# Modulation columns computed as rows, later inversion of sums, and a re-spaced second quarter in a fused transformer block

### Which function is being tuned?

```python
mod = (silu(c) @ wmod).reshape(8, 6, 1, -1)
sa, ca, ga, sb, cb, gb = (mod[:, i] for i in range(6))
ga = (2 * (ga >= 0) - 1) * maximum(abs(ga), 0.25)          # gb likewise
h = layernorm(x) * (1 + ca) + sa                            # x: 8 x 2048 x 1024
q, k, v = (heads(h @ W.T + b) for W, b in ...)              # 16 heads of 64
sim = q @ k.T + rel_emb[bucket(i - j)] * scale              # causal
x = x + ga * ((softmax(sim) @ v) @ Wo.T + bo)
h = layernorm(x) * (1 + cb) + sb
s = 127 / max(max(abs(h), -1), 1e-5)
hq = clip(round(h * s), -128, 127) / s                      # row-wise rounding to integers
x = x + gb * (hq @ (ternary * weight_scale).T + bias)       # ternary unpacked from 2-bit codes
```

### Which lines change?

Eight blocks of the modulation weights were the stationary side of products with two moving columns; now the activated vector is stationary and 256 columns of weights move, giving a row. ScalarE copies two blocks' row to one partition, and four tiny products (C1) turn it into columns. Loads of row tiles 2 and 3 move behind the fifth weight block, and the second bias table's writing and loading come later. In the first quarter the inversion is called for at 4 steps instead of 3 after the pair. In the second quarter's plan statistics, norms, unpacking, loads and key projections change places, and lags of the feed-forward behind the projection shrink. Rounding to integers of row tiles 8 to 11 goes from ScalarE to VectorE.

```diff
-INVERT = (3, 4, 6, 8)
+INVERT = (4, 4, 6, 8)
...
-BEHIND = {1: (("Z2", 3), ("H2", 8), ("AM", 10), ("QZ", 13), ("B", 16), ("T2", 18)),
+BEHIND = {1: (("Z2", 3), ("H2", 7), ("AM", 9), ("QZ", 12), ("B", 14), ("T2", 15)),
...
-        groups += two("O", t2) + two("F", t0) + b[1] + two("O", t3) + two("F", t1) + two("F", t2) + b[2] + two("F", t3)
+        groups += two("O", t2) + two("F", t0) + b[1] + two("F", t1) + two("O", t3) + two("F", t2) + b[2] + two("F", t3)
...
-    before = [("L1", 0), ("L1", 1)] + _norms(0) + [("LB",), ("M1", 0), ("M1", 1), ("M1", 2), ("M1", 3)] + _columns(0)
-    before += [("L1", 2), ("L1", 3)] + _norms(1) + [("LE",), ("M1", 4), ("M1", 5)] + _columns(1) + [("M1", 6), ("M1", 7)]
+    before = [("L1", 0), ("L1", 1)] + _norms(0) + [("LB",), ("M1", 0), ("M1", 1), ("M1", 2), ("C1", 1), ("M1", 3)] + _columns(0)
+    before += [("L1", 2), ("L1", 3)] + _norms(1) + [("C1", 3), ("M1", 4), ("M1", 5), ("M1", 6)] + _columns(1) + [("C1", 5), ("M1", 7), ("C1", 7)]
...
-    seq = [k0[1], ("L1", 4), q0[1], ("L1", 5), k0[2], *_norms(2), q0[2], ("XL", 8), ("XL", 9), v[1], *_columns(2),
+    seq = [k0[1], ("LE",), ("L1", 4), q0[1], ("L1", 5), k0[2], *_norms(2), q0[2], ("XL", 8), ("XL", 9), v[1], *_columns(2),
...
-    seq = [v[16], *wof[0:2], v[17], mg[6], *wof[2:4], v[18], *wof[4:6], v[19], *wof[6:8], v[20], *wof[8:10],
-           v[21], *wof[10:12], v[22], *wof[12:14], mg[7], *wof[14:16], ("BO",), v[23], ("PK", 4), k2[0], ("PK", 5),
-           ("WB", 0), ("PK", 6), ("WB", 1), ("PK", 7), k2[1], ("FB",), ("PK", 0), ("X2", 0), ("X2", 1),
-           ("X2", 2), k2[2], ("PK", 1), ("L1", 12), k2[3], ("PK", 2), ("L1", 13), ("PK", 3), ("ON",),
-           *_norms(6), ("XL", 14), ("XL", 15)]
+    seq = [v[16], *wof[0:2], ("L1", 12), v[17], mg[6], *wof[2:4], ("L1", 13), v[18], *wof[4:6], v[19], *wof[6:8],
+           v[20], *_norms(6), *wof[8:10], ("XL", 14), ("XL", 15), v[21], *wof[10:12], v[22], *wof[12:14], mg[7],
+           *wof[14:16], ("BO",), v[23], ("PK", 4), k2[0], ("PK", 5), ("WB", 0), ("PK", 6), k2[1], ("WB", 1), ("PK", 7),
+           k2[2], ("X2", 0), ("X2", 1), ("X2", 2), ("PK", 0), k2[3], ("FB",), ("PK", 1)]
...
+    rest = rest[:PARTS] + [("PK", 2)] + rest[PARTS:2 * PARTS] + [("PK", 3), ("ON",)] + rest[2 * PARTS:]
...
-            def first_columns(j):
-                if j == 0:
-                    e.wait_ge(v_set, 5)
-                elif j == 4:
-
-                    e.wait_ge(v_set, 6)
-                e.wait_ge(l_wma[j], 16)
-                at = 512 - 512 * (j // 4)
-                for n in (2 * (j % 4), 2 * (j % 4) + 1):
-                    for c in range(NCH):
-                        m = e.matmul(p_o[:, at + 2 * n:at + 2 * n + 2], wma[j][:, c, 128 * (n % 2):128 * (n % 2) + 128],
-                                     csil2[:, c, :], start=(c == 0), stop=(c == NCH - 1))
-                m.then_inc(t_m1, 1)
+            def first_rows(j):
...
+                e.wait_ge(l_wma[j], 16)
+                at = first_at(j)
+                for c in range(NCH):
+                    m = e.matmul(p_o[0:2, at:at + 256], csil2[:, c, :], wma[j][:, c, :],
+                                 start=(c == 0), stop=(c == NCH - 1))
+                m.then_inc(t_m1, 1)
+            def first_columns(j):
+
+                e.wait_ge(a_m1, j // 2 + 1)
+                if j == 1:
+                    e.wait_ge(v_set, 14)
+                for n in range(4):
+                    at = 2 * (4 * (j // 2 % 2) + n) + (0 if j < 4 else 512)
+                    m = e.matmul(p_o[:, at:at + 2], srow[0:1, 128 * n + 512 * (j // 2 % 2):128 * n + 512 * (j // 2 % 2) + 128],
+                                 one2f[:], start=True, stop=True)
+                m.then_inc(t_c1, 1)
...
+            def integers(t):
+                e.wait_ge(v_sc, 3 * t + 2)
+                e.wait_ge(t_t2, t)
+                e.tensor_scalar(q16[:], h2[:, t % 2, :], srs[:, t % 2:t % 2 + 1], float(ROUND),
+                                ALU.mult, ALU.add).then_inc(v_q16, 1)
...
+            def out_first_rows(j):
...
+                e.activation(srow[:, 512 * (j // 2 % 2):512 * (j // 2 % 2) + 512], p_o[0:1, at:at + 512],
+                             AF.Identity, bias=F0, scale=F1).then_inc(a_m1, 1)
...
-                for t in {0: (0, 1), 2: (2, 3)}.get(j, ()):
+                for t in {0: (0, 1), 4: (2, 3)}.get(j, ()):
                     load_x(t)
...
             spread_table(0, slice(0, 4))
+            e.wait_ge(t_m1, 7)
             spread_table(1, slice(4, NH))
-            e.wait_ge(t_m1, 6)
```

More of the change, by code:

```diff
@@ L207, in _make_order @@
         order.append(item)
-        if item[0] == "M1" and item[1] % 4 == 3:
-            order.append(("out", item))
+        if item in (("C1", 3), ("C1", 7)):
+            order.append(("out", ("M1", item[1])))
         elif item[0] in PSUM_KINDS and item[0] != "T1":
@@ L216, in _make_order @@
             put_out(("T1", 1, 0))
-        if item == ("M1", 7):
+        if item == ("C1", 7):
             put_out(("T1", 0, 1))
@@ L366, in build_nc @@
         ssum = rows4[64:65, :, :]
+        srow = rows4[0:1, :, :].rearrange("p a b -> p (a b)")
         cAr = place("cAr", [1, D], BF16, at_rows)
@@ L385, in build_nc @@
         one2, _ = sb("one2", [1, 2], F32R)
+        one2f, _ = sb("one2f", [1, 2], F32)
         st6, _ = sb("st6", [128, 2, 2, 6], F32)
@@ L479, in build_nc @@
         t_mk, t_sd, t_rb = sem("t_mk"), sem("t_sd"), sem("t_rb")
+        t_c1, a_m1, v_q16 = sem("t_c1"), sem("a_m1"), sem("v_q16")
         v_set, a_sil, a_tau, v_m1, v_ht, v_k, v_q, a_v = (
@@ L493, in hT, with first_at, rounded_wait @@
             return hT1 if qc == 1 else hT0
+        def first_at(j):
+            return (256 * j + 512 * (j // 4)) % 1024
+        def rounded_wait(e, t):
+            if t // 4 == 2:
+                e.wait_ge(v_q16, t - 7)
+            else:
+                e.wait_ge(a_q, t + 1 - 4 * (t // 4 == 3))
         def keys_wait(e, qc, d):
@@ L560, in tensor @@
             e.matmul(p_o[0:16, 0:128], srel[:], soh[:], start=True, stop=True).then_inc(t_tau, 1)
-            def first_columns(j):
-                if j == 0:
-                    e.wait_ge(v_set, 5)
-                elif j == 4:
-                    e.wait_ge(v_set, 6)
-                e.wait_ge(l_wma[j], 16)
-                at = 512 - 512 * (j // 4)
-                for n in (2 * (j % 4), 2 * (j % 4) + 1):
-                    for c in range(NCH):
-                        m = e.matmul(p_o[:, at + 2 * n:at + 2 * n + 2], wma[j][:, c, 128 * (n % 2):128 * (n % 2) + 128],
-                                     csil2[:, c, :], start=(c == 0), stop=(c == NCH - 1))
-                m.then_inc(t_m1, 1)
+            def first_rows(j):
+                if j == 0:
+                    e.wait_ge(v_set, 6)
+                elif j == 4:
+                    e.wait_ge(a_m1, 2)
+                elif j == 6:
+                    e.wait_ge(v_m1, 2)
+                e.wait_ge(l_wma[j], 16)
[4 more added lines that the diff above has]
+                m.then_inc(t_m1, 1)
+            def first_columns(j):
+                e.wait_ge(a_m1, j // 2 + 1)
[6 more added lines that the diff above has]
+                m.then_inc(t_c1, 1)
             def transposes(pr, g):
@@ L631, in bias_row @@
                     bank(("WB", half))
-                    e.wait_ge(v_set, 14)
+                    e.wait_ge(v_set, 15)
                     e.wait_ge(v_wo, NCH)
@@ L726, in transposed_integers @@
                 pb = bank(("T2", t), F16)
-                e.wait_ge(a_q, t + 1)
+                rounded_wait(e, t)
                 if t == 0:
@@ L767, in tensor @@
                 elif item[0] == "M1":
+                    first_rows(item[1])
+                elif item[0] == "C1":
                     first_columns(item[1])
@@ L807, in vector @@
             e.tensor_copy(one2[:], sinv[0:1, 0:2]).then_inc(v_set, 1)
+            e.memset(one2f[:], 1.0).then_inc(v_set, 1)
             def stats1(t):
@@ L818, in out_columns @@
             def out_columns(j):
-                e.wait_ge(t_m1, j + 1)
-                at = 512 - 512 * (j // 4)
+                e.wait_ge(t_c1, j // 2 + 1)
+                at = 512 * (j // 4)
                 c = 4 * (j // 4)
@@ L1016, in row_sizes @@
                 if t >= 2:
-                    e.wait_ge(a_q, t - 1)
+                    rounded_wait(e, t - 2)
                 e.tensor_scalar(srm[:, b:b + 1], sam[:, b:b + 1], 1e-5, 1.0 / 127.0,
@@ L1078, in vector @@
                     row_sizes(item[1])
+                elif item[0] == "QZ" and item[1] // 4 == 2:
+                    integers(item[1])
                 elif of[0] == "M1":
@@ L1104, in scalar @@
             e.activation(stau[:], stau[:], AF.Exp, bias=F0, scale=F1).then_inc(a_tau, 1)
+            def out_first_rows(j):
+                e.wait_ge(t_m1, j + 1)
+                at = first_at(j - 1)
+                if j == 5:
+                    e.wait_ge(t_c1, 2)
```

(6 more changed lines are left out.)

### What does the profiler show before the change?

The page is one execution under the profiler, slowest core; times in us unless marked ns, Lnnn a source line. Parts: engine busy times, 40 slices in busy tenths (PEclk is TensorE's granted clock), DMA queues, the critical chain, the costliest instruction groups (busy, mean ns, idle before and its releaser), DMA issues.

```text
span 745.3 us, 11791 instructions; the slowest of 8 cores (726.8 to 745.3 us)
## 1 busy us (share of the span) xinstructions
PE 603.3 (81%) x3073; PEld 264.8 (36%) x3073; DVE 362.3 (49%) x736; ACT 409.3 (55%) x492; POOL 105.5 (14%) x215
## 2 busy tenths in 40 slices
PE   2497878786897868769988997798989788988965
PEld 2493333443343223223433332233333233333322
DVE  3031554453243786744563276464323654454485
ACT  2013553453355446454768765576777778887042
POOL 6340212231110032001010010000000000000020
PEclk9999999999899898898999999999999999999988
DMA  7999957959595143152631111414520020303002
GB/s 222 309 230 203 251 169 152 204 130 294 154 202 138 24 121 92 24 92 34 119 98 65 10 33 24 80 43 119 107 39 6 9 64 9 94 9 92 30 29 85
DMA packets 36267, 78.46 MB, mean 105 GB/s; under 512 B 12510, under 2 KB 16510, under 8 KB 34798
## 3 DMA queue, kind: packets, MB, share of 16 engines
q0 software_dynamic: 16240, 51.87, 31.2%
q1 hardware_dynamic: 19966, 25.84, 12.1%
HBM read 82.22 MB, written 10.02 MB: 124 GB/s over the span
## 4 chain that ended last, share of the span: by engine, by line
PE 43%; ACT 13%; issue 13%; DMA 13%; DVE 13%; POOL 3%; DVEq 1%; ACTq 0%; SPq 0%; POOLq 0%
PE p_o L678 9%; PE p_f L596 9%; ACT sP L1112 8%; PE p_s L657 6%; DMA wma<-wma 5%; PE p_f L610 5%; PE p_f L696 4%; PE p_f L742 2%; DMA drec<-srec 2%; ACT rows L1125 2%; DVE sam L1013 2%; DVE x L992 2%; PE p_o L572 1%; DMA wst<-wo 1%; DMA x<-x 1%
## 5 line engine op out<-in xcount | busy, mean ns | idle before, releaser
L1112 ACT ACTIVATE sP<-p_s 128x1024 bf16<-128x1024 f32 (+1 forms) x320 | 270.8, 895 | 117.5 <-PE p_s L657 115.8
L678 PE MATMUL p_o<-sP,sV 128*65 128x512 bf16 (+3 forms) x640 | 149.4, 356 | 16.2 <-DVE sP L944 14.3
L657 PE MATMUL p_s<-sQ,sK 64*128 64x512 bf16 (+3 forms) x640 | 94.3, 351 | 31.3 <-ACT sP L1112 29.9
L944 DVE TENSOR_TENSOR sP<-sP,sE 128x480 bf16<-128x480 bf16 (+2 forms) x152 | 51.7, 360 | 138.3 <-ACT sP L1112 138.0
L596 PE MATMUL p_f<-hT,wqk_s 128*128 128x512 bf16 x368 | 93.3, 390 | 7.7 <-DVE sQ L855 3.9
L678 PEld LDWEIGHTS p_o<-sP,sV 128*65 128x65 bf16 x640 | 57.5, 111 | 94.6 <-issue 68.9
L610 PE MATMUL p_f<-wv_s,hT 128*128 128x512 bf16 x240 | 60.5, 393 | 11.1 <-DVE hT L836 5.7
L657 PEld LDWEIGHTS p_s<-sQ,sK 64*128 64x128 bf16 x640 | 24.6, 94 | 109.5 <-issue 107.9
L696 PE MATMUL p_f<-wo_s,sQ 128*128 128x512 bf16 x213 | 59.1, 401 | 0.0
L1224 POOL DMA_DIRECT2D wqk_s<-wqk x40 | 23.1, 579 | 243.7 <-PE p_f L596 204.2
L742 PE MATMUL p_f<-wf_s,qT 128*128 128x512 bf16 x208 | 54.1, 385 | 1.6 <-DVE x L992 1.6
(11 more groups left out here) (135 smaller groups left out, 622.9 us busy)
## 6 DMA issues: line engine op xcount, KB each, us to landing
wmb<-wmb POOLq DMA_DIRECT2D x32, 512.0 KB, 10.3
wqk_s<-wqk POOLq DMA_DIRECT2D x40, 256.0 KB, 5.4
wma<-wma POOLq DMA_DIRECT2D x8, 1024.0 KB, 30.7
x<-x SPq DMA_DIRECT2D x15, 512.0 KB, 4.7
out<-x SPq DMA_DIRECT2D x15, 512.0 KB, 3.1
sx<-x POOLq DMA_DIRECT2D x10, 512.0 KB, 14.1
srb<-drec SPq DMA_DIRECT2D x31, 128.0 KB
sx_first<-x POOLq DMA_DIRECT2D x6, 512.0 KB, 37.0
```

Of the source, the lines that this page charges most:

```text
L657: m = e.matmul(p_s[s % 2][:, 512 * hb + qoff:512 * (hb + 1)], sK[o:o + 64, kt // 4, d, 128 * (kt % 4):128 * (kt % 4 + 1)], sQ[qc % 2][o:o ...
L678: m = e.matmul(p_o[0:65, 512 * hb + qoff:512 * (hb + 1)], sV[:, kt, 2 * d + hb, :], sP[:, s % 4, hb, qoff:512], start=(kt == 0), stop=(kt ...
L944: e.tensor_mul(sP[:, s % 4, :, lo:lo + width], sP[:, s % 4, :, lo:lo + width], sE[:, 2 * d:2 * d + 2, skip:skip + width]).then_inc(v_p, 1)
L1112: e.activation(sP[:, s % 4, :, qoff:512], p_s[s % 2][:].rearrange("p (h j) -> p h j", h=2)[:, :, qoff:512], AF.Exp, bias=EXPB, scale=F1).t ...
```

### How long did it take before?

| | before |
|---|---|
| median of 3 runs | 742.95 us (742.68 to 749.33) |
| profiled execution, its time | 746.81 us |
| its span, the slowest core | 745.3 us (cores 726.8 to 745.3) |
| TensorE busy (matmul) | 603.3 us, 81% |
| VectorE busy | 362.3 us, 49% |
| ScalarE busy | 409.3 us, 55% |
| GpSimd busy | 105.5 us, 14% |

### What happened to the run time?

New time over old: 0.9906, so faster.

The changed kernel takes 0.9906 of the time of the kernel before, with a 95% interval of 0.9877 to 0.9934. That is 7 us faster (747.42 x 0.0094), about half of the 15 us that were forecast. The profiled execution took 738.30 us.

What follows compares the result with a forecast made beforehand. Bound by loads until about 60 us, then by the order in which engines serve one another; 742.95 - 5 - 5 - 6 - 2 gives about 725, said as 728 us for dense loads, range 712 to 743.

Steps and rivals of the forecast that it cites:

- The later inversion: First quarter: inverting one pair of steps later takes away most waits like the 8.69 us for sums from memory; 5 us.
- The opening: Opening: products as rows save perhaps 4 us, weights may come 2 us sooner; 5 us counted because later loads are dense.
- dense loads: Whole kernel: dense loads eat some of the summed gain, so the forecast is 728 us instead of about 725.
- The second quarter: Second quarter: spreading unpacking and norms returns a third of TensorE's 10.7 and 10.5 us waits, 6 us; shorter lags return part.
- The rounding: Fourth quarter: four roundings, each near 1.23 us, leave ScalarE, for whose exponentials TensorE waits; partly hidden, worth 2 us.
- The way to a slower kernel: First four tiles: TensorE waits for VectorE some 3 us each, opening stays load-bound; 752 us, slower by over 1% 0.08.

### Why was the prediction half right?

The change is 7 us faster (ratio 0.9906, interval 0.9877 to 0.9934), half of what was forecast, and the main cause of the difference is the later inversion: 5 us were to be won by it and nothing was. Put alone into the kernel before, it gave 1.0026 of the time (0.9985 to 1.0066), so that at most 1.1 us were won. In the traces it costs 1 to 4 us between the first pair's sums and the 24th pair's (of 32 pairs of heads, eight to a quarter), in each of five comparisons of two kernels that differ in little else. With the inversion alone put back after 3 steps the changed kernel took 0.985 of before (0.976 to 0.9945, three executions); that interval overlaps the changed kernel's, so the size of the loss rests on the traces.

The other three parts win. Measured in traces as means of the eight cores, the opening brings 2.7 us at the end, the new second quarter with its feed-forward some 4 us, all of it in the third quarter, and rounding by VectorE some 2 to 4 us in the last quarter. Less the 1 to 4 us this is near the 7 us, but the parts do not simply add up: with the old second quarter put back, the changed kernel's trace ended only 0.8 us later, since that kernel came 1.5 us better out of the first two quarters.

*The later inversion, forecast 5 us faster: this is the step that failed.* The prediction read a piece of 8.69 us in the chain, in which VectorE waits for the sums to come back from memory, and took it that most of it would go and be time won. It went, and so did TensorE's wait of 5.8 us behind it (mean of the cores). But between 120 and 200 us TensorE's waits fell by 1.0 us in all, not by 5. The reason is a step that the prediction left out: a pair of the first quarter lasts four steps, so an inversion after 4 steps falls into the next pair's work. VectorE then does it directly ahead of the copy of queries that TensorE waits for (1.2 us more), and TensorE waits longer for the transposes that ScalarE unpacks (1.7 us more) and for weights that are still on the way (1.9 us more, most of it on two cores). All eight traces agree: with the later inversion the first quarter takes 2 to 5 us less from the fifth to the seventh pair and loses that around it, so that it lasts 117.7 to 119.5 us from the first to the eighth pair, against 118.0 to 119.7 us with the earlier one. At the start of the second quarter, from the eighth to the tenth pair, the later inversion alone loses 4.6 us more: 3.0 us of longer waits, and 1.6 us of longer busy time for as many products, at a granted clock of 0.94 instead of 0.99. That the store of the seventh pair's inverses makes this loss was tried and is not so: with that pair alone put back, the loss of the changed kernel there stayed at 6.6 us. (With every pair's inversion put back 4.0 us of these were left, so they are the new second quarter's.) What makes the loss stays open. The return of the eighth pair's sums itself took longer, 7.9 to 10.0 us in the five kernels with the later inversion against 5.4 to 6.3 us in the three without (means of the cores), among weight loads of 0.5 MB each. The Trainium skill's page "DMA: Bandwidth & Descriptors" (section "Queues, rings and completion order") says that a transfer engine takes its rings in turn and each ring in order; no run here tells that apart.

*The opening, forecast 5 us.* The price at the first keys was right, 4.8 us sooner and 5.1 us with the opening alone, but the way there was not, so that this is in part luck. The prediction took 4 us from the shorter products and 2 us from weights that land sooner. Time from issue to landing of the eight weight blocks (KB each, median us), before and after:

```profile
wma<-wma POOLq DMA_DIRECT2D x8, 1024.0 KB, 30.7
wma<-wma POOLq DMA_DIRECT2D x8, 1024.0 KB, 22.6
```

The last block lands 8.0 us sooner (42.5 against 50.5 us, mean of the cores), and from its landing to the first keys it now takes 10.7 us where it took 7.5 us. All eight blocks are issued by 8.6 us in both kernels, ahead of the products, so the products do not hold their loads. The lead thus comes with the weights that land sooner; that the rows bring any of it is not shown, and the rows and the order of the loads were not tried apart. The other mis-sized term is what lasts: 2.7 us at the end. The next weights set the pace. Timeline of TensorE in after from 50 us:

```profile
51.26 4.99 PE L626 MATMUL p_s<-hT,wqk_s 128*128 128x512 bf16 x16 [2.51 <-ACT hT L1195]
...
74.75 3.89 PE L626 MATMUL p_f<-hT,wo_s 128*128 128x512 bf16 x10 [5.95 <-DMA wo_s<-wqk]
```

and in before:

```profile
59.70 4.95 PE L596 MATMUL p_s<-hT,wqk_s 128*128 128x512 bf16 x16 [2.50 <-ACT hT L1145]
...
78.72 2.32 PE L596 MATMUL p_f<-hT,wo_s 128*128 128x512 bf16 x10 [1.53 <-DMA wo_s<-wqk]
```

On these cores the first keys start 8.4 us sooner (59.70 to 51.26 us) and the block that both kernels wait for is there 4.0 us sooner, so half of the lead is spent in a wait of 5.95 us, against 1.53 us. The transfer engines are busy throughout: the profile gives them as fully busy from 60 to 90 us in both kernels (a share of 1.04, mean of the cores). The prediction named dense loads and took 3 us off its whole sum for them; it should have taken them off this term by looking up when the next weights land.

*The second quarter, forecast 6 us.* The size, 3.6 to 4.8 us, came near, but by another way, and so by luck. The prediction read waits of 10.7 us for sums with x and 10.5 us for table products on the slowest core and counted on a third of them. Over the eight cores these waits were 7.9 and 5.3 us from the eighth to the sixteenth pair, and they are 6.9 and 5.3 us after the change; waits for exponentials fell instead (7.0 to 1.0 us), new ones came, and the sum of TensorE's waits stayed (22.6 and 22.2 us). One of the new ones, of 3.1 us for VectorE's copy of a modulation row, belongs to the later inversion: it is gone when the inversion alone is put back, and stands at 1.7 us with the later inversion alone. The gain appears in the third quarter, since the new order of the feed-forward moved 16 of its products, 3.4 us of busy time, ahead into the second quarter, which did them in nearly the same time at a granted clock of 0.95 instead of 0.87 (262 to 345 us, means of the cores).

*The rounding, forecast 2 us.* Right: 2.2 to 3.0 us won between the 24th and the last pair in four kernels with it on VectorE; in three without, between 0.1 us won and 1.1 us lost. The operation takes 486 ns there and 1148 ns on ScalarE. In that stretch TensorE's wait for exponentials fell from 15.4 to 12.1 us, and with the rounding alone put back it is 14.3 us.

*The way to a slower kernel* (transposes of the integers following too soon, with waits for VectorE) shows as waits of TensorE, though for ScalarE's rounding: 2.7 us, mean of the cores, in the second quarter, against none before, with 0.9 us more for VectorE's copies of the transposes. It is real, but under a third of the 12 us that it was given.

### What carries over to other kernels?

A wait that an engine makes before a returning transfer is worth only what the work behind it can use: look at what stands next in each queue, and at when the next loads land, before counting it as gain. When a request is moved later by as many steps as its period has, it lands in the work of the next period; here it stood directly ahead of a copy that TensorE waits for. A wait read on the slowest core can be that core's own: one of 10.5 us here was 5.3 us as a mean of the cores. Where two stages differ in idle time, moving products from the full one into the gaps of the other shows up in the other stage's time, so keep the account by marks over the whole run and not by the stage that was edited.

### What did the runs show of the hardware?

A modulation block as a row, 8 products with 256 moving columns, took 1.09 us at a granted clock of 1.00 (2.4 GHz) and 1.87 us at 0.50 (1.2 GHz). The estimate of about 1 us holds for the higher level alone, and six of the eight blocks on the slowest core took 1.86 or 1.87 us. Products of line L591 in after, in two stretches (from:to, us, busy us and count of matmuls and of weight loads, granted clock, DMA share, GB/s):

```profile
36.40:38.40 2.00, 1.87 (x8) 0.85 (x8) 0.50 1.04 322
45.10:46.30 1.20, 1.09 (x8) 0.58 (x8) 1.00 0.96 174
```

Before, a block with 16 weight loads of 128 columns took 3.54 us:

```profile
45.17 3.54 PE p_o L572 x16
```

The records of the clock in before begin only at 61 us or later, so the level of these products is not on record; against 1.87 us a block as a row saves 1.7 us, against 1.09 us 2.5 us. The detour over a row takes much of that back. From the opening of after:

```profile
45.16 1.09 PE L591 MATMUL p_o<-wma,csil 128*2 128x256 f32 x8
46.34 0.59 ACT L1153 ACTIVATE rows<-p_o 1x512 f32<-1x512 f32 x1 [3.38 <-PE p_o L591]
47.05 1.62 PEld L602 LDWEIGHTS p_o<-one2f,rows 1*128 1x128 f32 x8 [1.10 <-issue]
47.08 1.68 PE L602 MATMUL p_o<-one2f,rows 1*128 1x2 f32 x8 [0.83 <-ACT rows L1153]
```

After every two blocks follow a wait of TensorE, here of 0.83 us, in which the copy of 0.59 us falls, and the four tiny products (eight rows in the trace), here 1.68 us: together 2.5 us for two blocks. The four tiny products take longer here than the eight that do the work; another four took 1.05 us.

A small transfer's time varies widely: the 31 returns of sums of 4 KB took 2.6 us to land in the median and 12.5 us at most in after (3.3 and 9.7 us in before). The longest in after ran beside weight loads of 0.5 MB each, with the transfer engines at a share of 0.99 (211.5 to 224 us).
